# A decoder's second feed-forward: 39 gathered tiles of token and expert pairs in place of every expert over every token

**Profile.** The page is one execution under the profiler, slowest core; times in us unless marked ns, Lnnn a source line. Parts: engine busy times, 40 slices in busy tenths (PEclk is TensorE's granted clock), DMA queues, the critical chain, the costliest instruction groups (busy, mean ns, idle before and its releaser), DMA issues.

```text
span 1231.2 us, 25260 instructions
## 1 busy us (share of the span) xinstructions
PE 1084.4 (88%) x8851; PEld 574.4 (47%) x8851; DVE 826.4 (67%) x1914; ACT 790.5 (64%) x1403; POOL 326.9 (27%) x315
## 2 busy tenths in 40 slices
PE   3988988988999788999978898888889988899998
PEld 1222222223554455777643222222266765677776
DVE  4877778864454677776757888777266546666665
ACT  1466666866566566788844777776654436678885
POOL 4001102021000553565532110000000014456663
PEclk8588778979999899999988999888899998899999
DMA  7030102001110000010010110100000000000001
GB/s 213 1 100 22 32 10 69 18 1 48 35 35 6 18 19 18 19 27 27 19 44 14 48 48 1 48 10 1 1 1 2 1 10 18 10 27 27 28 10 36
DMA packets 29805, 34.51 MB, mean 28 GB/s; under 512 B 3398, under 2 KB 24167, under 8 KB 29492
## 3 DMA queue, kind: packets, MB, share of 16 engines
q1 hardware_dynamic: 29684, 32.90, 9.2%
HBM read 23.98 MB, written 9.44 MB: 27 GB/s over the span
## 4 chain that ended last, share of the span: by engine, by line
PE 59%; DVE 11%; issue 6%; ACT 4%; DMA 2%; POOL 2%; SPq 1%; DVEq 0%; ACTq 0%; POOLq 0%
PE pv L1173 7%; PE small L1047 5%; PE small L1048 5%; PE small L1049 5%; PE mx L1047 5%; PE mx L1049 5%; PE mx L1048 5%; PE mx L1119 5%; DVE mneg L1425 3%; PE small L1149 3%; DVE xn L1383 2%; PE small L1180 1%; PE pv L1170 1%; DMA qs<-planes 1%; PE small L1208 1%
## 5 line engine op out<-in xcount | busy, mean ns | idle before, releaser
L948 ACT ACTIVATE pt<-small 128x512 f32<-128x512 f32 (+1 forms) x608 | 330.3, 598 | 186.4 <-PE small L1149 114.1
L1425 DVE TENSOR_REDUCE mneg<-mx 128x1 f16<-128x512 f32 x512 | 323.0, 685 | 86.7 <-PE mx L1119 84.9
L998 ACT ACTIVATE pt<-small,b 128x512 f32<-128x512 f32 x288 | 197.7, 688 | 114.1 <-PE small L1049 100.1
L1119 PE MATMUL mx<-ks,qs 32*128 32x512 f16 x512 | 138.0, 424 | 50.2 <-DVE mneg L1425 32.7
L1173 PE MATMUL pv<-pt,va 128*32 128x512 f32 x1024 | 158.8, 696 | 3.2 <-ACT pt L948 3.0
L665 POOL TENSOR_TENSOR cross<-pt,cross 128x512 f16<-128x512 f32 x102 | 121.9, 1198 | 134.3 <-ACT cross L871 93.2
L1047 PE MATMUL mx<-w2h,cross 128*128 128x128 f16 x768 | 142.1, 223 | 2.7 <-DVE mneg L1425 1.7
L1119 PEld LDWEIGHTS mx<-ks,qs 32*128 32x128 f16 x512 | 32.2, 92 | 235.5 <-issue 213.5
L1049 PE MATMUL mx<-w2h,cross 128*128 128x128 f16 x768 | 142.0, 222 | 0.0
L1048 PE MATMUL mx<-w2l,cross 128*128 128x128 f16 x768 | 142.0, 222 | 0.0
L1598 DVE SCALAR_TENSOR_TENSOR x<-mx,gate,x 128x128 f32<-128x128 f32 x240 | 83.3, 348 | 79.6 <-PE mx L1049 71.7
(11 more groups left out here) (208 smaller groups left out, 1992.5 us busy)
## 6 DMA issues: line engine op xcount, KB each, us to landing
qs<-planes SPq DMA_DIRECT2D x48, 128.0 KB, 2.1
planes<-ch SPq DMA_DIRECT2D x40, 128.0 KB, 2.4
w1f<-in_w SPq DMA_DIRECT2D x18, 256.0 KB, 2.6
w2f<-in_w SPq DMA_DIRECT2D x18, 256.0 KB, 2.7
planes<-cl SPq DMA_DIRECT2D x20, 128.0 KB, 2.4
ks<-planes SPq DMA_DIRECT2D x20, 128.0 KB, 2.1
wf<-in_pack SPq DMA_DIRECT2D x1, 1416.0 KB, 6.7
x<-in_x SPq DMA_DIRECT2D x4, 256.0 KB, 6.3
```

Source lines behind the costliest of these rows:

```text
L948: eng.activation(pt[0:rows, t % NPT, :], small[0:rows, score_bank[u], :], ACT.Exp, scale=scale)\
L998: eng.activation(hid[:, unit % 2, ft, :], small[:, score_bank[u], :], ACT.Gelu_apprx_tanh, bias=b1[:, int(ph == FFN1), e, ft:ft + 1]).then ...
L1119: mm(mx[:, u % NMX, :], qs[r, slot_of[ph, n], tile(qt)], ks[r, ks_slot[ph, n], :], start=True, stop=True)\
L1425: eng.tensor_reduce(mneg[:, n % 2, qt, r:r + 1], mx[:, u % NMX, :], AX.X, ALU.max, negate=True)\
```

**Old kernel.**

| | us |
|---|---|
| median of 3 runs (lowest to highest) | 1237.56 (1229.43 to 1241.11) |
| the profiled execution, its own time | 1232.99 |
| its span | 1231.2 |
| PE busy | 1084.4 (88%) |
| DVE busy | 826.4 (67%) |
| ACT busy | 790.5 (64%) |
| POOL busy | 326.9 (27%) |

**Computes.**

```python
# x: (4, 512, 128); 8 experts, ew1 (8, 128, 512), ew2 (8, 512, 128); shared expert sh_w1, sh_w2
router_probs = softmax(einsum('bsd,de->bse', x, gate_w) + gate_b)
expert_values, expert_indices = top_k(router_probs, k=2)
expert_values = expert_values / (sum(expert_values) + 1e-09)
h = gelu(einsum('bsd,edi->bsei', x, ew1) + eb1)
all_outputs = einsum('bsei,eid->bsed', h, ew2) + eb2
weights_E = (one_hot(expert_indices, E) * expert_values[..., None]).sum(axis=2)
moe_out = einsum('bse,bsed->bsd', weights_E, all_outputs)
return x + _mlp(x, sh_w1, sh_b1, sh_w2, sh_b2) + moe_out    # x normalised before it comes in here
```

**Modification.** The eight experts of the second feed-forward are no longer computed over all tokens. The pairs of token and expert are ranked on DVE and PE, so that each expert's pairs lie in whole tiles of 128; 4096 pairs and 8 experts fill at most 39 tiles, and always 39 are computed. For each tile POOL gathers 128 rows of the normalised tokens from DRAM with an indirect DMA, PE transposes them, SP loads the halves of the weights of that tile's expert, the tile goes up and down, and POOL scatters its 128 result rows to DRAM with another indirect DMA. At the end the two results of every token are loaded back and added with their gates. The four units of the shared expert are computed before the tiles. The weights are split on POOL during the second self-attention and kept in DRAM as fp16 halves, of 1 KB a row each. Cut to its core:

```diff
+PAIRS = 2 * NT
+TILES = (TOPK + E * (P - 1)) // P
+LAG = 3
+NW, NG, NY, NR, NX = 3, 8, 4, 4, 4
...
+    def ffn_sparse(before):
+        units = [(0, tb) for tb in range(B)]
+        shared = [("up", FFN1) + units[i] + (ft,) for i in range(2) for ft in range(FT)]
+        for i, (e, tb) in enumerate(units):
+            for t in range(QT):
+                if i + 2 < len(units):
+                    shared.append(("up", FFN1) + units[i + 2] + (t,))
+                shared.append(("down", FFN1, e, tb, t))
+        first = 4 * FT
...
+        shared = shared[first:]
+        put("logits", FFN1, h=1)
+        put("soft", FFN1)
+        put("top2")
+        for x in shared[:FT]:
+            put(*x)
+        put("rank", h=1)
+        for x in shared[FT:2 * FT]:
+            put(*x)
+        put("inverse", h=1)
+        shared = shared[2 * FT:]
+        side = [(("gT", FFN1, 0), 1)]
+        for tb in range(B):
+            side += [(("bias", FFN1, tb), 1)] + ([(("gT", FFN1, tb + 1), 1)] if tb + 1 < B else [])
+        for x in shared:
+            put(*x)
...
+        for i in range(TILES + LAG):
+            if i % 2 == 0 and i < TILES:
+                put("gathered", i // 2, h=1)
+            if i < TILES:
+                put("rup", i)
+            if i >= LAG:
+                put("rdown", i - LAG)
+            if i % 4 == 2 and side:
+                put(*side[0][0], h=side[0][1])
+                side = side[1:]
...
+        for x, h in side + extra:
+            put(*x, h=h)
+        for b in range(B):
+            put("final", b)
...
-    ffn(FFN1, cross1_tail)
+    ffn_sparse(cross1_tail)
...
+        tokens1 = nc.dram_tensor("tokens1", (NT * P, D), F32).ap()
+        halves = nc.dram_tensor("halves", (E, 2, P, 2, F), F16).ap()
+        routed = nc.dram_tensor("routed", (3 * NT * P + TILES * P, D), F32).ap()
...
+        def routed_weights(second, i):
+            k = i % NW
+            part = (w1f, w2f)[second][:].bitcast(F16) if k == 2 else words_w[second][:, 2 * F * k:2 * F * (k + 1)]
+            return part.rearrange("p (v f) -> p v f", v=2)
...
+            def load_routed_first(i):
+                expert_reg[i] = nc.sync.value_load(expert_no[0:1, i:i + 1], min_val=0, max_val=E - 1)
+                sp.dma_start(routed_weights(0, i), halves[bass.ds(expert_reg[i], 1), 0].rearrange("o p v f -> (o p) v f"))\
+                    .then_inc(sem(f"first_loaded{i % NW}"), 16)
+            def load_routed_second(i):
+                sp.dma_start(routed_weights(1, i), halves[bass.ds(expert_reg[i], 1), 1].rearrange("o p v f -> (o p) v f"))\
+                    .then_inc(sem(f"second_loaded{i % NW}"), 16)
...
+                if key == ("inverse",):
+                    sp.wait_ge(sem("halves_stored"), 16 * 4 * E)
+                    sp.wait_ge(sem("experts_known"), 1)
+                    for i in range(NW):
+                        load_routed(i)
+                if kind == "rup" and args[0] + NW < TILES:
+                    sp.wait_ge(sem("st_filled"), routed_up(args[0]))
+                    load_routed_first(args[0] + NW)
+                if kind == "rdown" and args[0] + NW < TILES:
+                    sp.wait_ge(sem("mx_filled"), routed_down(args[0]))
+                    load_routed_second(args[0] + NW)
...
+            for slot_no in range(NY):
+                sp.wait_ge(sem(f"routed_stored{slot_no}"), 16 * len(range(slot_no, TILES, NY)))
+            def load_back(b):
+                for k in range(2):
+                    rows = routed[(k + 1) * NT * P + b * S:(k + 1) * NT * P + (b + 1) * S]
+                    sp.dma_start(back[:, b % 2, k], rows.rearrange("(t p) d -> p t d", p=P))\
+                        .then_inc(sem(f"back_loaded{b % 2}{k}"), 16)
+            load_back(0)
+            load_back(1)
             for b in range(B):
-                down_summed(sp, FFN1, E, b)
+                sp.wait_ge(sem("final_summed"), b + 1)
+                if b + 2 < B:
+                    load_back(b + 2)
...
+            PREPARE_AT = {("mT", SELF1, 2): (0, 1), ("mT", SELF1, 6): (2,), ("mT", SELF1, 10): (3, 4), ("mT", SELF1, 12): (5,),
+                          ("mT", SELF1, 14): (6, 7)}
+            def prepare(e):
+                if e:
+                    pool.wait_ge(sem("halves_stored"), 16 * 4 * e)
+                else:
...
+                eng.dma_start(w1f[:], a["w1"][1, e + 1]).then_inc(sem("expert_loaded"), 16)
+                eng.dma_start(w2f[:], a["w2"][1, e + 1]).then_inc(sem("expert_loaded"), 16)
+                pool.wait_ge(sem("expert_loaded"), 32 * (e + 1))
+                eng.tensor_copy(w1h[:, 0, :], w1f[:]).then_inc(sem("halves_high"), 1)
+                eng.tensor_copy(w2h[:, 0, :], w2f[:]).then_inc(sem("halves_high"), 1)
...
+                pool.wait_ge(sem("halves_low"), 2 * e + 2)
+                for second, low, half in ((0, 0, w1h), (0, 1, w1l), (1, 0, w2h), (1, 1, w2l)):
+                    eng.dma_start(halves[e, second, :, low], half[:, 0, :]).then_inc(sem("halves_stored"), 16)
+            def gather(i):
+                eng.indirect_dma_start(gathered[:, i % NG, :], None, tokens1[:, :],
+                                       bass.IndirectOffsetOnAxis(ap=source[:, i:i + 1], axis=0))\
+                    .then_inc(sem(f"gathered{i % NG}"), 16)
...
+                if kind == "rdown":
+                    i, = args
+                    pool.wait_ge(sem("mx_read"), routed_down(i))
+                    eng.indirect_dma_start(routed[:, :], bass.IndirectOffsetOnAxis(ap=target[:, i:i + 1], axis=0),
+                                           ry[:, i % NY, :], None).then_inc(sem(f"routed_stored{i % NY}"), 16)
+                    if i + NG < TILES:
+                        helper_filled(pool, helper_of["gathered", i // 2])
+                        gather(i + NG)
...
+                elif kind == "gathered":
+                    q, = args
+                    n = P * len(pair(q))
+                    helper_filled(act, hb)
+                    if q >= NX:
+                        act.wait_ge(sem("st_filled"), routed_up(pair(q - NX)[-1]))
+                    copy(xgh[:, q % NX, 0:n], small[:, helper_bank[hb], 0:n]).then_inc(sem("xgh_ready"), 1)
+                elif kind == "rup":
+                    i, = args
+                    act.wait_ge(sem("st_filled"), routed_up(i))
+                    if i >= NR:
+                        act.wait_ge(sem("rlow_made"), i - NR + 1)
+                    eng.activation(rhid[:, i % NR, :], small[:, score_bank[at[key]["st"]], :], ACT.Gelu_apprx_tanh)\
+                       .then_inc(sem("st_read"), 1)
+                    for k in ([i - 1] if i else []) + ([i] if i == TILES - 1 else []):
+                        act.wait_ge(sem("st_read"), routed_up(k))
+                        if k >= NR:
+                            act.wait_ge(sem("mx_filled"), routed_down(k - NR))
+                        copy(rhigh[:, k % NR, :], rhid[:, k % NR, :]).then_inc(sem("rhigh_made"), 1)
...
+                elif kind == "rank":
+                    pe.wait_ge(sem("mask_made"), 1)
+                    helper_free(hb)
+                    flat = t1[:].rearrange("p e t -> p (e t)")
+                    mm(o[:, 0:P], ones[:], flat, start=True, stop=True)
+                    mm(o[:, P:2 * P], cst("tri"), flat, start=True, stop=True).then_inc(sem("helper_filled"), 1)
+                elif kind == "inverse":
+                    helper_free(hb)
+                    for k in range(PAIRS):
+                        if k % NT == 0:
+                            pe.wait_ge(sem("placed"), k // NT + 1)
+                        last = mm(o[:, 0:2 * TILES], slots16[:, k, :], tiles16[:, k].rearrange("p v i -> p (v i)"),
+                                  start=k == 0, stop=k == PAIRS - 1)
+                    last.then_inc(sem("helper_filled"), 1)
+                elif kind == "gathered":
+                    q, = args
+                    for i in pair(q):
+                        pe.wait_ge(sem(f"gathered{i % NG}"), 16 * (i // NG + 1))
+                    helper_free(hb)
+                    for n, i in enumerate(pair(q)):
+                        last = nc.tensor.transpose(o[:, tile(n)], gathered[:, i % NG, :], cst("ident"))
+                    last.then_inc(sem("helper_filled"), 1)
+                elif kind == "rup":
+                    i, = args
+                    bank = small[:, score_bank[at[key]["st"]], :]
+                    wt = routed_weights(0, i)
+                    col = tile(i % 2)
+                    pe.wait_ge(sem(f"first_loaded{i % NW}"), 16 * (i // NW + 1))
+                    helper_read(pe, helper_of["gathered", i // 2])
...
+                    st_free(at[key]["st"])
+                    for ft in range(FT):
+                        out = bank[:, tile(ft)]
+                        mm(out, b1r[:, tile(ft)], of_expert[:, i:i + 1].to_broadcast([BROWS + E - 1, P]), start=True, stop=False)
```

(203 more changed lines are left out.)

59 lines of the change are left out of this document (53 added, 6 removed).

**After the run.** Change in run time: +0.83%.

The kernel with the change takes 1236.97 us (median of 20 runs, 1224.97 to 1258.35), the kernel before 1233.03 us (median of 20 runs). The ratio, from which disturbed runs are left out, is 1.0083 with a 95% interval of 1.0051 to 1.0115; the plain medians lie 0.3% apart. Nothing is won, and by a little the change loses. The profiled execution took 1234.35 us, with a span of 1232.5 us.

What follows compares the result with a forecast made beforehand. POOL's indirect DMAs were taken to bound the tiles: 2.4 us each, 94 us for 39, from 1095 to 1189; 20 us of end gives a span of 1209 instead of 1231.2, so a median of 1214 us, range 1172 to 1255.

Steps and rivals of the forecast that it cites:

- 1.5 us of PE: Routed expert tiles: 28 matmuls of 128 columns a tile, priced by their columns at 1.5 us on PE.
- So PE is no longer the limit: Routed expert tiles: PE needs 1.6 us a tile, 62 us for 39, below the 2.4 us reckoned a tile.
- What goes away: Dense stage: the 32 units of the routed experts, 5.26 us each on PE, 168 us in all, go.
- The PE term of a tile: Routed expert tiles: 1.5 us of matmuls on PE, 1.6 us with two or so transposed blocks.
- The clock: Slow side: PE's clock falls where it is sparse, 0.64 where it was busy 1.74 of 5 us.
- POOL and the DMA engines: Routed expert tiles: two indirect DMAs of 1.2 us on POOL, 2.4 us a tile; loads and rows 2.3 us.
- The head: Between routing's end at about 1058 and the tiles' begin at about 1095: ranks and slots, inverse matmuls, gather, first tile.
- the serial piece: Ahead of the tiles: about 20 us of DVE work for ranks and slots, then 8 us to the first tile.
- The end: After the tiles: last scatter and loads back, 2.5 us each, 32 multiply-adds, 11 us, and the store: 20 us.
- The strongest way to the other side: Tiles: indirect DMA of 1.8 us on POOL, 3.6 us a tile, kernel about 1261 us; slower by over 1%: chance 0.20.

**Why the prediction was wrong.**

The prediction was 1214 us, 1.9% faster than the median shown before; measured was 1236.97 us, 0.8% slower than before by the ratio of the runs. The main cause: each of the 39 gathered tiles cost 3.64 us in place of the 2.4 us reckoned, because PE and not POOL or the DMA engines bounded them. The number that shows it: with nothing but the bias operands padded from 40 to 128 partitions the kernel took 1194.52 us, a ratio to before of 0.9719 in place of 1.0083, and its tiles 101 us in place of 142. The step that failed is the one from "1.5 us of PE" by the columns to "So PE is no longer the limit". Of the 48 us by which the tiles were priced too low, about 27 are PE's 3.1 us a tile at the full clock against 2.4; some 17 are the lower clock, by an estimate; about 4 are left over.

- **What goes away** was right. The prediction priced the 32 dense expert units at 168 us, and they are gone. It also took the splitting of the weights on POOL during self-attention as hidden, and PE did the same work in the same windows there, 41.75 and 44.25 us.
- **The PE term of a tile failed.** It priced the 28 matmuls of a tile by their columns, 1.5 us, and took no more than 1.6 us with the transposes. The trace shows 1.62 us for the up part and 0.67 for the down part at the full clock. The four bias matmuls, on 40 partitions among ones on 128, each cost about 0.2 us more than their columns: about 0.1 us before and 0.1 us behind. In the trace neither their weights nor the next ones are loaded under the matmul ahead. Padded to 128 partitions, the up part took 0.89 us, and the 28 matmuls 0.89 and 0.67, or 1.56 us, against the 1.5 predicted. The Trainium skill says in TensorEngine Tiling (Array Packing), section Key Properties, that changing the tiling mode drains the TensorE. The trace agrees with such a drain at every change between 40 and 128 rows, 0.14 to 0.16 us from start to start in place of 0.06. Which mode the 40 rows were run in, and whether the drain or the late load of the weights is the cost, no run here shows.
- **A wait was not priced.** The transposes of a gathered pair stand directly ahead of the tile that needs them, so the transposes and the wait of 1.09 us behind them, for the cast and the subtraction, keep PE from the tile for 1.48 us (1152.60 to 1154.08), or 0.7 us a tile. The prediction had the transposes at 0.1 us a tile and the wait at nothing. With the transposes moved one tile earlier alone the kernel took 1220.83 us, a ratio to before of 0.9933 in place of 1.0083. In the whole change a pair of tiles so takes 6.16 us at the full clock (1154.08 to 1160.24), or 3.1 us a tile.
- **The clock** was named as a help to the slow side, where PE is sparse. It did act, but the sum had no term for it, and by its modelled busy time PE was not sparse: it worked at 1.2 GHz from 1072 to 1107 us, busy 32.06 of 35 us, and for a part of 1168 to 1192, busy 21.61 of 24. A pair there took 9.24 us (1078.55 to 1087.79). Over all tiles the granted clock was 0.82, so about 36% of 142 us, 51 us, lay at the lower level, some 5.5 pairs at 3.1 us more each: 17 us, an estimate. In the runs of the kernel the time goes with the clock: 1224.97 us at a mean of 0.900, 1243.11 us at 0.876. What lowered it within the tiles stays open: PE's waits were alike, 1.0 to 1.1 us a pair, in stretches at either level.
- **POOL and the DMA engines**, the supposed limit at 2.4 us a tile, were priced well but did not bind. The DMA share of 0.54 over 142 us makes 2.0 us a tile at a full share, where 2.3 were reckoned. An indirect DMA took 1.0 to 1.2 us with 0.3 us between two, and at full use POOL goes at 2.56 us a tile. That became the limit only once the bias was padded: 101 us for 39 tiles is 2.59 us each, close to the 2.4 of the prediction. With 36 of 39 weight loads left out the kernel took 1237.33 us, no faster.
- **The head** was 30 us too dear: it had the tiles begin at 1095 us, and they begin at 1065. It started from the gates' end in the trace of before, 1058 us, but that time was set by where the steps stood among dense units. With the steps moved up the gates ended at 1034.4 us, which is 24 of the 30 us; the serial piece behind them took 31 us in place of 37, the other 6.
- **The end** was 20 us in the sum and 25.5 us measured. The rest of the last tile, about 2.5 us, was not in it, and of the loads back for the third and fourth sequences, which wait for buffers, 3.9 us stand on the chain that ended last.

The sum with what was measured: 1209 us, plus 48 for the tiles, minus 30 for the head, plus 5.5 for the end, is 1232.5 us, the span. The tiles' price ate the whole gain. That the forecast missed by no more than 23 us is luck: with the head right it would have been about 1184 us. The strongest way to the other side, an indirect DMA of 1.8 us on POOL, was the wrong one; its 3.6 us a tile is the measured 3.64 by coincidence, as the indirect DMAs took 1.0 to 1.2 us and PE set the 3.64.

**What to carry to other kernels.**

Before calling an engine free because its columns or bytes have shrunk, go through its instructions in order and ask of each change of shape and each hand-over to another engine what it adds; small tiles pay these per tile. Keep the number of partitions the same through a dense run of matmuls: a bias operand with zero rows added kept the count of matmuls and gave back 42 us, about half of it through the clock. And when a producer has a fixed pace, look at what a faster consumer does while it waits. With the padded bias the kernel took 1194.52 us; with the waits for the transposes taken away as well it took 1206.65, with long stops and a granted clock of 0.82 in place of 0.98. That the stops cost the clock is the likely reading, not a tested one.

**What the runs showed of the hardware that was not expected.**

- A matmul on 40 partitions among fp16 matmuls of 128x128 takes, at the full clock, 0.31 us from the start of its predecessor to that of its successor, where two steps on 128 partitions take 0.11. The modelled durations (0.21 to 0.23 us for both kinds) do not show it; only the starts do.
- An indirect DMA of 128 rows of 512 bytes holds POOL about 0.97 us in most cases and up to 1.48, in the mean 1.0 to 1.2, with 0.3 us between two. It landed 2.8 to 4.5 us after its issue in the medians of the four traces looked at.
- The same tiles ran at a granted clock of 0.98 with the padded bias alone, where no wait of PE was longer than 1.8 us, and of 0.82 with the transposes one tile earlier too, where there were eight waits of 2.8 to 6.0 us, each followed by a stretch at 0.50. Short waits alone do not keep the clock up: with the bias on 40 partitions, and again no wait of the tiles longer than 1.8 us, it was 0.82 as well.
